# A graph layer and a mixture of experts on one core: node update, router and dispatch inside the edge loop

**Profile.** One profiled execution on the slowest core, in us unless ns is written; L12 is line 12 of the kernel. 1 busy time (PEld: TensorE's weight loads), 2 busy tenths in 40 slices (PEclk: granted clock), 3 DMA queues, 4 the chain that ended last, 5 costly groups with the idle time before them and its releaser, 6 DMA issues. The chain is left out here.

```text
span 4187.3 us, 33834 instructions
## 1 busy us (share of the span) xinstructions
PE 1799.8 (43%) x7720; PEld 1366.4 (33%) x7721; DVE 1495.2 (36%) x2680; ACT 869.0 (21%) x1491; POOL 1880.5 (45%) x1919
## 2 busy tenths in 40 slices
PE   4224433343344333433443334433430252999910
PEld 4113322333233323332333233322330241666600
DVE  6313332333233323332333233323338623222246
ACT  3111111111111111111111111111115320333333
POOL 1055555555555555555555555555543353000055
PEclk8656666666666666666666666666665555999955
DMA  4243333333333333333333333333322223333333
GB/s 147 61 116 99 100 97 98 99 100 97 99 98 101 97 98 98 101 97 99 97 102 97 98 97 102 97 99 96 103 76 83 86 75 89 91 96 96 96 95 107
DMA packets 245458, 405.92 MB, mean 97 GB/s; under 512 B 91587, under 2 KB 175356, under 8 KB 239152
## 3 DMA queue, kind: packets, MB, share of 16 engines
q0 software_dynamic: 89952, 258.34, 22.2%
q1 hardware_dynamic: 146448, 146.93, 11.8%
q10 hardware_dynamic: 9024, 0.30, 0.1%
HBM read 357.00 MB, written 48.39 MB: 97 GB/s over the span
## 5 line engine op out<-in xcount | busy, mean ns | idle before, releaser
L1085 POOL DMA_INDIRECT gat<-table,idx x1666 | 1579.7, 948 | 1363.6 <-DVE msg L1189 822.7
L1142 PE MATMUL ps_sum<-msg,hot 128*128 128x264 f32 x3332 | 1089.1, 485 | 659.8 <-issue 513.6
L1142 PEld LDWEIGHTS ps_sum<-msg,hot 128*128 128x128 f32 x3332 | 794.1, 244 | 862.4 <-issue 699.1
L1174 DVE TENSOR_REDUCE ps_looked<-ps_look 128x144 f32<-128x432 f32 x196 | 115.2, 588 | 1382.3 <-remote 1262.7
L1128 PE MATMUL ps_look<-dst_split,hotT 128*128 (+1 forms) x1666 | 127.6, 219 | 1098.6 <-ACT hotT L1100 1090.6
L1189 DVE TENSOR_TENSOR msg<-gat,ps_weight 128x2304 f32<-128x2304 f32 x196 | 473.0, 2413 | 269.3 <-ACT ps_weight L1110 269.3
L1128 PEld LDWEIGHTS ps_look<-dst_split,hotT 128*128 128x128 bf16 x1666 | 126.4, 155 | 1166.5 <-issue 1122.7
L1098 ACT ACTIVATE hotT<-dst_row,neg_id 128x4352 bf16<-128x4352 int16 x49 | 192.2, 3922 | 1311.4 <-remote 1306.1
L2017 POOL DMA_INDIRECT back<-expert_out,slot_g x98 | 113.1, 1154 | 516.7 <-DVE spare L2060 487.7
L1110 ACT ACTIVATE ps_weight<-score 128x72 f32<-128x72 f32 x196 | 44.4, 226 | 1166.2 <-issue 1020.6
L1186 DVE TENSOR_TENSOR hot<-ps_iota,rel 128x1152 f32<-128x1152 f32 x196 | 251.0, 1281 | 0.0
(11 more groups left out here) (337 smaller groups left out, 1539.3 us busy)
## 6 DMA issues: line engine op xcount, KB each, us to landing
dst_row<-dst_half SPq DMA_DIRECT2D x49, 1088.0 KB
gat<-table,idx POOLq DMA_INDIRECT x1666
w_sb<-in_L_ffn_w_dram SPq DMA_DIRECT2D x8, 2048.0 KB, 17.2
xt<-dispatched SPq DMA_DIRECT2D x111, 128.0 KB, 2.1
b_t<-in_L_ffn_b_dram SPq DMA_DIRECT2D x109, 128.0 KB, 3.0
expert_out<-o_sb SPq DMA_DIRECT2D x105, 128.0 KB, 1.7
table<-rows SPq DMA_DIRECT2D x49, 128.0 KB, 1.7
x_all<-in_x_dram SPq DMA_DIRECT2D x6, 896.0 KB, 10.6
```

Of the source, the lines that this page charges most:

```text
L1085: pool.indirect_dma_start(gat[:, GSTART[g] + k, :], None, table, bass.IndirectOffsetOnAxis(ap=idx[g][:, k:k + 1], axis=0)).then_inc(landed ...
L1142: last = pe.matmul(ps_sum[:, 0:SUM], hot[:, m, k, :], msg[:, m, k, :], start=(g == 0 and k == 0), stop=(g == NG - 1 and k == n - 1))
L1174: dve.tensor_reduce(looked[:, 0:n, :], ps_look[m][:, 0:n * SPLIT * 2 * HEADS].rearrange("p (j c h) -> p j h c", c=SPLIT, h=2 * HEADS), AX. ...
```

**Starting point.**

| what | value |
|---|---|
| median of 3 runs | 4188.13 us (4186.56 to 4188.57) |
| profiled execution | 4189.09 us, its span 4187.3 us |
| busy: PE, DVE, ACT, POOL | 43%, 36%, 21%, 45% |
| stretch 470 to 3150 us (edge loop): PE, DVE, ACT, POOL busy | 1091, 875, 418, 1430 of 2680 us |
| stretch 3150 to 3512 us (stage4, route): PE, DVE, ACT, POOL busy | 95, 195, 128, 169 of 362 us |
| granted TensorE clock (of 1) in the two stretches | 0.67, 0.50 |
| gathers of the loop (L1085) | 1666, 948 ns each, 0.30 us between two |
| indirect stores of route (L1502) | 98, 965 ns each, 0.30 us between two |
| VectorE: add of the sum (L1168), statistics of one tile (L1363), reciprocal | 0.43, 0.41, 0.20 us |

**Computes.**

```python
# graph layer, on the layer-normed x
hh = (x @ W).reshape(n, H, D)
scores = leaky_relu(s_src[src] + s_dst[dst]); e = exp(scores - m[dst])
alpha = e / segment_sum(e, dst)[dst]
out = segment_sum(hh[src] * alpha, dst).reshape(n, H * D) + x
out = elu(layernorm(out) * gamma + beta)              # the node update, first half
x = x_in + out                                        # the node update, second half
# feed-forward layer, on the layer-normed x
topk_vals, topk_idx = top_k(x @ gate_w + gate_b, 2)   # the router
topk_w = softmax(topk_vals)
h = relu(x @ w1[e] + b1[e]); expert_out = h @ w2[e] + b2[e]
y = x + sum(topk_w * expert_out[topk_idx]); out = x + layernorm(y) * fgamma + fbeta
```

**Change tried.** The node update, the router and the dispatch of a tile run inside the edge loop. In the loop's tile t, VectorE takes the sum of tile t-1 straight from PSUM and makes its node update in pieces after the groups; the router of tile t-2 runs in pieces beside it; GpSimd sends the rows of tile t-3 to the two places after its first group of gathers. A class `Finish` holds the buffers, the semaphores and the pieces, each for one tile. What is left of the last two tiles, and the last three sends, follow in a stage of their own (`last_tiles`), and both weight tensors load from its start, a quarter of w1 and of w2 in turn; the experts' stage waits for a quarter at its first use. Constants and parameters are made in stage2. The first three tiles stand ahead of the loop, which begins with tile 3.

```diff
 # stage3
+            for t in range(DEPTH):                      # DEPTH = 3
+                body(t, t == 0, t)
+            with eng.Fori(DEPTH, FULL) as it:
+                body(it, False, DEPTH)
+            body(FULL, False, DEPTH, True)
 # GpSimd, tile t
                 for g in range(NG):
                     ...
+                    if g == 0 and old >= 3:
+                        finish.send(pool, t - 3, dispatched, pool_turn)
 # ScalarE, tile t
+                if old >= 1:
+                    finish.norm_inner(act, t - 1)
+                    finish.root_inner(act, t - 1)
+                    if old >= 2:
+                        finish.root_outer(act, t - 2)
+                    act.preload_act_table(ACT.Exp)
                 for g in range(NG):
+                    if g == 1: finish.centre(t - 1), norm_outer(t - 2), turned(t - 2)
+                    if g == 2: finish.lower(t - 1), odds(t - 2)
                     if g == NG - 1 and not last:
                         rows(t + 1, False)
                     ...
 # TensorE, tile t
                 for g in range(NG):
                     look of the next group
+                    if g == 1 and old >= 2:
+                        finish.vote(pe, t - 2, ps_route)
                     total(t, g, head)
+                    if g == 0 and old >= 2:
+                        finish.turn(pe, t - 2, ps_t)
+                    if g == 1 and old >= 2:
+                        finish.ranks(pe, t - 2, ps_route)
 # VectorE, tile t
                 columns(t, head)
-                if not head:
-                    add(t - 1)
+                if old >= 1:
+                    finish.sums(dve, link, t - 1, ps_sum)
                 for g in range(NG):
                     group(t, g, head)
+                    if g == 0: finish.scale_inner(t - 1), scale_outer(t - 2)
+                    if g == 1: finish.lift(t - 1), choose(t - 2)
+                    if g == 2: finish.join(t - 1), place(t - 2)
 # stage6, TensorE
-            pe.wait_ge(w1_in, 64)
-            pe.wait_ge(w2_in, 64)
+                    pe.wait_ge(w_ready, (e >> (EXPERTS // 4).bit_length() - 1) + 1)
```

More of the change, by code:

```diff
@@ L51 @@
 QUAD = 4
+DEPTH = 3
+LINKS = 29
 SLOPE = 0.2
@@ L166, in build @@
[L166 to L171, removed]
@@ L1040, in stage3, with over_tiles @@
         msg_ready = sem("msg_ready")
-        sum_done = sem("sum_done")
-        added = sem("added")
+        sum_done, added = finish.sum_done, finish.added
+        dve_chain = sem("dve_chain3")
         block = ctx.enter_context(nc.Block())
[L1045 to L1050, removed]
+        def over_tiles(eng, body, link=None):
+            for t in range(DEPTH):
+                body(t, t == 0, t)
+            with eng.Fori(DEPTH, FULL) as it:
+                if link:
+                    link.loop(it, DEPTH, LINKS)
+                body(it, False, DEPTH)
+            if link:
+                link.end(FULL - DEPTH)
+            body(FULL, False, DEPTH, True)
         @block.sync
@@ L1055, in of_group, with tile @@
                 return v[bass.ds(lo, WIN)].rearrange("(p e) -> p e", e=WCH)[:, GSTART[g]:GSTART[g] + GROUPS[g]]
-            def tile(t, head, last=False):
+            def tile(t, head, old, last=False):
                 lo = sp.value_load(lo_i[0:1, bass.ds(t, 1)], min_val=0, max_val=E)
@@ L1100, in rows, with tile @@
                 act.activation(hotT[:, :], hotT[:, :], ACT.Relu, bias=1.0, scale=-1.0).then_inc(hotT_ready, 1)
-            def tile(t, head, last=False):
+            def tile(t, head, old, last=False):
+                if old >= 1:
[4 more added lines that the diff above has]
+                    act.preload_act_table(ACT.Exp)
                 for g in range(NG):
                     m, n = g % 2, GROUPS[g]
+                    if g == 1 and old >= 1:
+                        finish.centre(act, t - 1)
+                    if g == 1 and old >= 2:
+                        finish.norm_outer(act, t - 2)
+                        finish.turned(act, t - 2, ps_t)
+                    if g == 2 and old >= 1:
+                        finish.lower(act, t - 1)
+                    if g == 2 and old >= 2:
+                        finish.odds(act, t - 2)
                     if g == NG - 1 and not last:
@@ L1151, in tile @@
                         look(t + 1, 0, False)
+                    if g == 1 and old >= 2:
+                        finish.vote(pe, t - 2, ps_route)
                     total(t, g, head)
+                    if g == 0 and old >= 2:
+                        finish.turn(pe, t - 2, ps_t)
+                    if g == 1 and old >= 2:
+                        finish.ranks(pe, t - 2, ps_route)
+            pe.wait_ge(finish.gate_in, 32)
             look(0, 0, True)
@@ L1192, in group, with tile @@
                                   ALU.mult).then_inc(msg_ready, 1)
-            def tile(t, head, last=False):
+            def tile(t, head, old, last=False):
                 columns(t, head)
-                if not head:
-                    add(t - 1)
+                if old >= 1:
+                    finish.sums(dve, link, t - 1, ps_sum)
                 for g in range(NG):
                     group(t, g, head)
+                    if g == 0 and old >= 1:
+                        finish.scale_inner(dve, link, t - 1)
+                    if g == 0 and old >= 2:
+                        finish.scale_outer(dve, link, t - 2)
+                    if g == 1 and old >= 1:
+                        finish.lift(dve, link, t - 1)
+                    if g == 1 and old >= 2:
+                        finish.choose(dve, link, t - 2, ps_route)
+                    if g == 2 and old >= 1:
+                        finish.join(dve, link, t - 1)
+                    if g == 2 and old >= 2:
+                        finish.place(dve, link, t - 2, ps_route)
+            link = Chain(dve, dve_chain)
             dve.tensor_scalar(neg_id[:, :], node_id[:, :], -1.0, None, ALU.mult).then_inc(iota_ready, 1)
@@ L1203, in _ @@
             dve.wait_ge(iota_ready, 2)
-            over_tiles(dve, tile)
-            add(FULL)
+            dve.wait_ge(finish.par_in, 32)
+            over_tiles(dve, tile, link)
+            finish.sums(dve, link, FULL, ps_sum)
 def spread_tiles(v, n=GRP):
@@ L1271, in group @@
[L1271 to L1307, removed]
-                                       bias=nmr[:, tile(k, g)], scale=rstd[:, tile(k, g)]).then_inc(xn_ready, 1)
-                if two_before:
-                    act.wait_ge(low_ready, g - 1)
-                    act.activation(low[:, s, :, :], low[:, s, :, :], ACT.Exp).then_inc(exp_ready, 1)
-                if before:
-                    act.wait_ge(norms.scale_ready, g + 1)
-                    for k in range(GRP):
-                        act.activation(z[:, 1 - s, k, :], acc[:, tile(k, g - 1), 0:D].rearrange("p a d -> p (a d)"),
-                                       ACT.Identity, bias=nmr_g[:, k:k + 1], scale=rstd_g[:, k:k + 1]).then_inc(z_ready, 1)
-                if this:
-                    act.wait_ge(norms.var_ready, g + 2)
-                    act.activation(std_g[:, :], var_g[:, :], ACT.Sqrt).then_inc(norms.std_ready, 1)
-                    act.preload_act_table(ACT.Exp)
-            over_passes(act, one_pass)
-            act.wait_ge(norms.var_ready, NGRP + 2)
-            act.activation(rstd[:, :], nmr[:, :], ACT.Sqrt).then_inc(norms.std_ready, 1)
@@ new lines, in __init__ @@
+        self.rden = sb("rden", [P, HEADS])
+        self.stats1, self.stats2 = sb("stats1", [P, 6]), sb("stats2", [P, 6])
+        self.mv1, self.mv2 = sb("mv1", [P, 2]), sb("mv2", [P, 2])
+        self.var1, self.var2 = sb("var1", [P, 1]), sb("var2", [P, 1])
+        self.std1, self.std2 = sb("std1", [P, 1]), sb("std2", [P, 1])
+        self.rstd1, self.nmr1 = sb("rstd1", [P, 1]), sb("nmr1", [P, 1])
+        self.ones_row = sb("ones_row", [1, P])
+        self.ones_sq, self.before = sb("ones_sq", [P, P], BF16), sb("before", [P, P], BF16)
@@ new lines, in parameters, with x @@
+    def parameters(self, sp, gamma, beta, gate_w, gate_b):
+        sp.dma_start(self.gam[:, :], gamma.unsqueeze(0).to_broadcast([P, D])).then_inc(self.par_in, 16)
+        sp.dma_start(self.bet[:, :], beta.unsqueeze(0).to_broadcast([P, D])).then_inc(self.par_in, 16)
+        sp.dma_start(self.gw[:, :, :], gate_w.rearrange("(a p) e -> p a e", p=P)).then_inc(self.gate_in, 16)
+        sp.dma_start(self.gb[:, :], gate_b.unsqueeze(0)).then_inc(self.gate_in, 16)
+    def x(self, a):
+        return one(self.x_all[:, bass.ds(a, 1), :])
@@ new lines, in scale_inner, with lift @@
+    def scale_inner(self, dve, link, a):
+        dve.wait_ge(self.std1_ready, a + 1)
+        link(dve.reciprocal(self.rstd1[:, :], self.std1[:, :]))
+        dve.scalar_tensor_tensor(self.nmr1[:, :], self.mv1[:, 0:1], -1.0, self.rstd1[:, :], ALU.mult,
+                                 ALU.mult).then_inc(self.scale1_ready, 1)
+    def lift(self, dve, link, a):
```

(139 more changed lines are left out.)

377 lines of the change are left out of this document (115 added, 262 removed).

**Outcome.** New time over old: 1.0015, so close to no change.

| | before | after |
|---|---|---|
| median, 40 runs each side by side | 4187.21 us | 4193.18 us |
| profiled execution: its time, its span | 4189.09, 4187.3 us | 4193.99, 4192.1 us |
| busy: PE, DVE, ACT, POOL | 43, 36, 21, 45% | 43, 41, 24, 43% |
| VectorE's first to last add of a sum (48 tiles) | 316.6 to 3149.8 us | 314.3 to 3471.0 us |
| one tile of the loop, on average | 59.03 us | 65.77 us |

The ratio after to before is 1.0015, with a 95% interval of 1.001 to 1.002: the kernel is slower by 0.15%, next to nothing. The forecast was 4120 us.

A forecast was written before the change was run, and what follows sets the result against it. The prediction took the edge loop as bound by a cycle between GpSimd's gathers and the work after them: 4188 - 305 + 235 = 4118 us, given as 4120 us, 8 times in 10 between 3990 and 4330 us.

The forecast's parts named there:

- 305 us saved behind the loop: Between last sum and list stage: 369 us removed, an estimated 60 us for the last tiles in its place, net about 305 us.
- 235 us lost in it: In the edge loop: added node sums and sends, together 5 us a tile for some 47 tiles, cost 235 us.
- The node sums between the sum of a tile and group 0 of the next: On VectorE before group 0: about 2.4 us a tile, all counting because GpSimd has only 1.46 us idle there.
- The two stores, 2.5 us a tile: On GpSimd, said to set the period: two sends a tile at 1.27 us each add 2.5 us.
- the forecast 5 us: In each loop tile: node sums and two sends together add 5 us.
- Router, join and place in VectorE's idle time: After groups 1 and 2, where VectorE waits over 20 us: these pieces fall there, with no cost added.
- The way to the other side: In the loop: longer bodies meet resumption after drained gathers twice a tile, 5 us more each, 4350 us; slower given 0.40.

**Why the prediction was wrong.**

The kernel was forecast at 4120 us and took 4193 us, with no gain over the 4187 us before. The forecast was: 305 us saved behind the loop, 235 us lost in it.

**The main cause.** The two stores of each tile made GpSimd wait for the router's places. In the loop after the change GpSimd's long wait, 21.7 us in the tile read and 21.3 us on average, stands ahead of the first store and ends with the write of the places; before, it stood ahead of the gathers of group 3, 15.6 us, and ended with the message. Each tile took 65.8 us instead of 59.0, which over 48 tiles is 323.5 us, and this used up the 316.2 us saved behind the loop. With the stores moved behind the gathers of group 3 and everything else kept, the kernel took 3977.6 us, 4% less than the 4144.8 us of the kernel before on the same chip, and the loop lost about 3.2 us a tile instead of 6.7 (an estimate from the times of that chip). So about half of the loop's loss is the place of this wait.

**Saved: 305 us, measured 316.2 us. Right.** From the last sum to the lists the time fell from 370.0 to 53.8 us, where 60 us had been estimated for the last tiles. That the weights would be there in time was right too: from the lists to the end it took 667.3 us, before 667.5 us.

**The node sums between the sum of a tile and group 0 of the next, 2.4 us a tile: priced right, put on the wrong path.** In the trace they run from 2018.28 to 2020.71, 2.4 us. They were said to count in full because GpSimd had only 1.46 us of idle time before group 0's gathers. After the change GpSimd has no idle time there at all: it starts its run of 34 gathers later in VectorE's work, behind the places, and asks for group 0's message long after it is written. With the stores moved back the wait for the message is there again, and the sums may be part of the 3.2 us that a tile then costs more than before.

**The two stores, 2.5 us a tile: this is the step that failed.** Their issue takes 2.6 us, as said. But "two sends on GpSimd, which is the engine that sets the period" priced only the issue. A store also waits, and what it waits for was not followed back: the places of tile t-3 are written in VectorE's previous tile, behind the messages of groups 1 and 2. That wait was put at nothing. By the three parts of the cycle, GpSimd's issues grew by 1.4 us (44.9 against 43.45, which holds a stop of 1.46 us that is gone), the time from the last gather to TensorE's signal by 1.2 us (5.9 against 4.8), and the work from this signal to GpSimd's gate by 4.6 us (15.8 against 11.1); together 7.2 us in the tile that was read. That the loop's loss, 6.7 us a tile, came out as near to the forecast 5 us as it did is luck: a wait of no price stood beside 2.4 us that were not on the path.

**Router, join and place in VectorE's idle time: wrong.** It was said that they fall where VectorE waits over 20 us. The idle time was not a property of the place in the code. It is the wait for a signal of TensorE that comes late, in the tiles read after the last gather of a run, and it moved: now it stands ahead of ScalarE's copy of the transposed rows (31.6 us), and VectorE waits 28.2 us for ScalarE in turn. The lift, the choice, the join and the places now come after this wait, between it and GpSimd's gate, and are paid in full.

**The way to the other side.** The prediction named as its strongest rival that resumption only after the gathers drain "hits every engine in the loop", and that the longer bodies meet it twice a tile, 4350 us. In the kernel after they meet it once, at another place. The idea was near, its form wrong; the long wait stayed one wait of about the same length (ScalarE's 28.7 us before, 31.6 us after) and what followed it grew. That engines of the loop depend on the run of gathers was shown by a pause in the kernel before: with GpSimd waiting for its gathers to land in the middle of the tile, which adds a wait and takes nothing away, VectorE and ScalarE went on 0.4 us after the pause and the kernel fell from 4144.8 to 3815.6 us (one run).

**What stays open.** Why TensorE's signals come late during a run of gathers was not found. The same pause in the kernel after gave 3831.3 us and not the 3380 to 3770 us expected: part of the late signals remain, and how much of the remaining 7 us a tile against the kernel before with the pause (58.2 against 51.3, on two chips) is added work was not separated. The same holds for the 3.2 us a tile that stay with the stores moved.

**What to carry to other kernels.**

Before an operation is put on the engine that sets the period, follow back what it will wait for, to the place where that is written in the other engines' order: the issue time of 2.6 us was the small part here, the wait the large one. Idle time on other engines is room for more work only if it does not end in a late signal; work that falls between that signal and the busy engine's next gate is paid in full. Where a loop has one long wait, try the same operation at other places of the busy engine's order, and try a wait more: with two stores moved the changed kernel came 4% below the kernel before, and a wait of 2.7 us added to the kernel before gained 8% (one run).

**What the runs showed of the hardware.**

Waits on TensorE's signals ended late while GpSimd issued indirect gathers, in the mid-loop tiles up to 27 us after the trace's end of the matmul. In the kernel before, the lookup of group 3:

```profile
2005.23 0.60 PE L1128 MATMUL ps_look<-dst_split,hotT 128*128 x8
2006.72 3.61 PE L1142 MATMUL ps_sum<-msg,hot 128*128 128x264 f32 x15 [0.89 <-issue]
```

Its signal was needed by VectorE at 2006.6, and VectorE and ScalarE went on at 2032.3 and 2032.4. It was the lookup before, the transposes and the router's matmuls after, and, in the kernel before with one more wait on GpSimd, the sum of a tile: in the waits looked at in the six traces, the signal that came late was TensorE's. Signals between VectorE, ScalarE and GpSimd passed in under 1 us in these tiles. The first tile of the kernel before, with gathers being issued without a stop from 215 to 290 us, shows both, and shows that a late signal can arrive in the middle of a run:

```profile
239.75 0.60 PE L1128 MATMUL ps_look<-dst_split,hotT 128*128 128x48 bf16 x8
...
272.96 0.95 POOL L1085 DMA_INDIRECT gat<-table,idx  x1 [0.30 <-issue]
274.07 0.57 DVE L1174 TENSOR_REDUCE ps_looked<-ps_look 128x128 f32<-128x384 f32 x1 [30.23 <-remote]
274.22 0.95 POOL L1085 DMA_INDIRECT gat<-table,idx  x1 [0.30 <-issue]
```

This lookup, done at 240.35, was seen 33.7 us later. VectorE's score then released ScalarE at 275.38, as soon as it was written (275.35), while the next lookup, shown as done at 258.9 and needed by VectorE from 278.7 on, was seen at 299.4. It is not the loop's branch: this first tile stands unrolled ahead of the loop.

How late a signal comes goes roughly with how long GpSimd has been issuing since its last stop of over 1 us. In the waits read, three signals that the trace has as sent 6 us after such a stop were seen within 0.8 us (transposes in the kernel after with the stores moved and with the pause, 0.04 us each; a lookup in the kernel before). A lookup 7 us after a stop was seen 3.4 us late, five signals 10 to 15 us after one were 9 to 27 us late, and the transposes of the kernel after and the first tile's lookup, 24 and 25 us after one, were 27 and 34 us late. One does not fit: in the kernel before with the pause, TensorE's sum, 5.5 us after a stop, was seen 6.2 us late. This is a list of twelve waits and no rule.

TensorE itself was slow in this time, one matmul every 1.4 to 3.5 us (a record may be missing in the longest gap) with "issue" ahead of them:

```profile
2075.43 0.38 PE L1142 MATMUL ps_sum<-msg,hot 128*128 128x264 f32 x1 [1.66 <-issue]
2077.53 0.60 PE L1142 MATMUL ps_sum<-msg,hot 128*128 128x264 f32 x1 [1.71 <-issue]
2079.63 0.60 PE L1142 MATMUL ps_sum<-msg,hot 128*128 128x264 f32 x1 [1.51 <-issue]
```

This looks like an engine short of instructions, but the records do not bear it out: the DMA queues of the kernel before (packets, MB, share of 16 engines) show no instruction packet between 500 and 3000 us. Whether every load of instructions is recorded as a packet is not known.

```profile
q0 software_dynamic: 68225, 197.99, 28.8%
q1 hardware_dynamic: 35798, 47.89, 6.7%
```

The Trainium skill, "Runtime: NRT & Kernel Launch", section "Instruction fetch mechanics", says that a taken branch to a target outside the resident window forces a fetch by DMA; the trace shows none here, and the unrolled tile waits the same. The Trainium skill, "Perfetto Trace Analysis", section "Summary: the profiler window per engine type", says that TensorE's end is an estimate and that the travel of its signal is not in the window. So "done at" above is the trace's estimate, and whether the last matmul or its signal is late can't be told from these traces. That the lateness hangs on the run of gathers is shown by the kernel before with a pause of 2.7 us in it: the signal came 0.4 us after the pause, 3.1 us after the gather ahead of it, and the kernel took 8% less.
